# Convolution stage of a decoder layer: two adds for the slot sum, a root on ScalarE for the norm, both gate halves in one product

### What is the reference?

```python
x = x + attention(layernorm(x))                      # 16 heads, rotary, causal
x = x + long_conv(ctx, ctx, layernorm(x), taps, D)   # below
x = x + ffn(layernorm(x))                            # below

def long_conv(k, v, q, taps, D):      # 32 groups of head_dim 8, L = 512
    kv = einsum('bhil,bhjl->bijhl', k_, v_)
    y = causal_convolution(kv, taps)                 # by FFT of length 2 L
    return einsum('bijhl,bhil->bjhl', y + kv * D, q_)

def ffn(x):                           # E = 8 experts, DFF = 2048
    router_logits = x @ gate_w.T
    _, sel = top_k(router_logits.sum(axis=0), 2)     # two experts for all rows
    rw = softmax(router_logits[:, sel], axis=1)
    h = gelu(x @ w1[sel] + b1[sel])
    return sum_n rw_n * (h @ w2[sel] + b2[sel])
```

### What was edited?

- The slot sum on VectorE, one reduction over four strided slots, becomes two adds of two contiguous operands: 128 x 1024 (slots 0, 1 with 2, 3), then 128 x 512.
- The integer guess of the inverse root goes. VectorE takes the reciprocal of the variance, ScalarE its square root, and one Newton round follows in place of three. The small VectorE operations of the norm have a second tensor operand in place of an immediate one.
- The two halves of the gate lie side by side, so the high part of the rows is multiplied with both in one product of 16 columns: 8 products in place of 12 for a head. The two halves of the logits are kept apart and are summed by one add at the start of the expert part.

```diff
--- before.py
+++ after.py
@@ -34,7 +34,7 @@
 SCALE = float(HD) ** -0.5
 EPS = 1e-5
 MAGIC = float(0x5F3759DF)
-NEWTON, ACT_NEWTON = 12, 15
+NEWTON, ACT_NEWTON = 12, 5
 MASKED = -1.0e30
 
 
@@ -759,7 +759,8 @@
 
         ident = sb("conv_ident", [P, P])
         gate_rows = sb("gate_rows", [CI, C])
-        gateT_hi, gateT_lo = sb("gateT_hi", [P, KT, CI], F32R), sb("gateT_lo", [P, KT, CI], F32R)
+        gate_both = sb("gate_both", [P, KT, 2 * CI], F32R)
+        gateT_hi, gateT_lo = gate_both[:, :, 0:CI], gate_both[:, :, CI:2 * CI]
         ctx_rows, res_rows = sb("ctx_rows", [P, C]), sb("res_rows", [P, C])
         mid_rows = [sb(f"mid_rows{i}", [P, C]) for i in range(2)]
         q_rows = sb("q_rows", [P, C])
@@ -770,13 +771,14 @@
         pairs = [sb(f"pairs{i}", [P, KT, PAIR]) for i in range(2)]
         kv_hi, kv_lo = ([sb(f"kv_{w}{i}", [P, KT, PAIR], F32R) for i in range(2)] for w in ("hi", "lo"))
         terms = [sb(f"terms{i}", [P, KT, TERM]) for i in range(2)]
-        acc = sb("acc", [P, KT, P])
+        acc = sb("acc", [P, KT, 2 * P])
         zT_hi, zT_lo = sb("zT_hi", [P, KT, P], F32R), sb("zT_lo", [P, KT, P], F32R)
 
         stats, mean_var = sb("conv_stats", [P, 2, 6]), sb("conv_mean_var", [P, 2, 2])
         var_eps, rstd, newt = sb("conv_var_eps", [P, 2]), sb("conv_rstd", [P, 2]), sb("conv_newt", [P, 2])
         minus_mean, shift = sb("minus_mean", [P, 2]), sb("shift", [P, 2])
         half_var, three_halves = sb("half_var", [P, 2]), sb("three_halves", [P, 1])
+        inv_var, eps2, minus_one, minus_half = (sb(nm, [P, 2]) for nm in ("inv_var", "eps2", "minus_one", "minus_half"))
 
         psum = [ctx.enter_context(nc.psum_tensor(f"conv_bank{i}", [P, 512], F32)) for i in range(8)]
         y_bank = (psum[0:2], psum[2:4])
@@ -882,18 +884,17 @@
 
                 done, base = S["newton_done"], (step.n + 1) * ACT_NEWTON
                 act.wait_ge(S["guess_done"], step.n + 2)
+                act.activation(rstd[:], inv_var[:], ACT.Sqrt).then_inc(S["root_done"], 1)
+                act.wait_ge(S["root_done"], step.n + 2)
                 act.activation(newt[:], rstd[:], ACT.Square).then_inc(done, 1)
-                for i in range(3):
-                    act.wait_ge(done, base + 5 * i + 1)
-                    for w in range(2):
-                        act.activation(newt[:, w:w + 1], newt[:, w:w + 1], ACT.Identity, bias=three_halves[:],
-                                       scale=half_var[:, w:w + 1]).then_inc(done, 1)
-                    act.wait_ge(done, base + 5 * i + 3)
-                    for w in range(2):
-                        act.activation(rstd[:, w:w + 1], rstd[:, w:w + 1], ACT.Identity, scale=newt[:, w:w + 1]).then_inc(done, 1)
-                    act.wait_ge(done, base + 5 * i + 5)
-                    if i < 2:
-                        act.activation(newt[:], rstd[:], ACT.Square).then_inc(done, 1)
+                act.wait_ge(done, base + 1)
+                for w in range(2):
+                    act.activation(newt[:, w:w + 1], newt[:, w:w + 1], ACT.Identity, bias=three_halves[:],
+                                   scale=half_var[:, w:w + 1]).then_inc(done, 1)
+                act.wait_ge(done, base + 3)
+                for w in range(2):
+                    act.activation(rstd[:, w:w + 1], rstd[:, w:w + 1], ACT.Identity, scale=newt[:, w:w + 1]).then_inc(done, 1)
+                act.wait_ge(done, base + 5)
                 for w in range(2):
                     ins = act.activation(shift[:, w:w + 1], minus_mean[:, w:w + 1], ACT.Identity, scale=rstd[:, w:w + 1])
                 ins.then_inc(S["shift_done"], 1)
@@ -925,7 +926,7 @@
                 if last:
                     at = last.n if isinstance(last.n, int) else act.snap(last.n)
                     act.wait_ge(S["logits_done"], last.n + 1)
-                    act.activation(logits[:, bass.ds(at * CI, CI)], logit_bank[:, 0:CI], ACT.Copy).then_inc(S["logits_out"], 1)
+                    act.activation(logits[:, bass.ds(at * 2 * CI, 2 * CI)], logit_bank[:, 0:2 * CI], ACT.Copy).then_inc(S["logits_out"], 1)
                 if out:
                     ge(act, S["z_turned"], out.n)
                     norm_apply(step, 1, z_rows[:], out_rows[:], S["out_normed"])
@@ -954,12 +955,14 @@
                 dve.memset(view(t[:], 8 * P + 64, [[TERM, KT], [1, 64]]), 0.0).then_inc(S["terms_zeroed"], 1)
             dve.wait_ge(S["gate_turned"], 1)
             src = z_bank[:, 0:KT * CI].rearrange("p (k e) -> p k e", k=KT)
-            dve.tensor_copy(gateT_hi[:], src).then_inc(S["gate_split"], 1)
+            dve.tensor_copy(gateT_hi, src).then_inc(S["gate_split"], 1)
             dve.wait_ge(S["gate_split"], 1)
-            dve.tensor_tensor(gateT_lo[:], src, gateT_hi[:].bitcast(F32), ALU.subtract).then_inc(S["gate_split"], 1)
+            dve.tensor_tensor(gateT_lo, src, gateT_hi.bitcast(F32), ALU.subtract).then_inc(S["gate_split"], 1)
             dve.memset(mean_var[:], 0.0).then_inc(S["norm_cleared"], 1)
             dve.memset(three_halves[:], 1.5).then_inc(S["norm_cleared"], 1)
-            dve.wait_ge(S["norm_cleared"], 2)
+            for const, value in ((eps2, EPS), (minus_one, -1.0), (minus_half, -0.5)):
+                dve.memset(const[:], value).then_inc(S["norm_cleared"], 1)
+            dve.wait_ge(S["norm_cleared"], 5)
             dve.wait_ge(S["terms_zeroed"], 4)
 
             def norm_stats(h, w, rows):
@@ -982,17 +985,12 @@
                         dve.wait_ge(stats_chain[0], front.n * 2 + 2)
                     if tail:
                         dve.wait_ge(stats_chain[1], tail.n * 2 + 2)
-                    dve.tensor_scalar(var_eps[:], mean_var[:, :, 1], EPS, None, ALU.add).then_inc(chain, 1)
-                    dve.tensor_scalar(minus_mean[:], mean_var[:, :, 0], -1.0, None, ALU.mult).then_inc(chain, 1)
-                    dve.tensor_scalar(half_var[:], mean_var[:, :, 1], EPS, -0.5, ALU.add, ALU.mult).then_inc(chain, 1)
-                elif n == 1:
-                    dve.wait_ge(chain, base + 3)
-                    dve.tensor_scalar(newt[:].bitcast(I32), var_eps[:].bitcast(I32), 1, None,
-                                      ALU.logical_shift_right).then_inc(chain, 1)
+                    dve.tensor_tensor(var_eps[:], mean_var[:, :, 1], eps2[:], ALU.add).then_inc(chain, 1)
+                    dve.tensor_tensor(minus_mean[:], mean_var[:, :, 0], minus_one[:], ALU.mult).then_inc(chain, 1)
                 else:
-                    dve.wait_ge(chain, base + 4)
-                    dve.tensor_scalar(rstd[:].bitcast(I32), newt[:].bitcast(I32), -1.0, MAGIC,
-                                      ALU.mult, ALU.add).then_inc(S["guess_done"], 1)
+                    dve.wait_ge(chain, base + 2)
+                    dve.tensor_tensor(half_var[:], var_eps[:], minus_half[:], ALU.mult).then_inc(chain, 1)
+                    dve.reciprocal(inv_var[:], var_eps[:]).then_inc(S["guess_done"], 1)
 
             def products(h, lb):
 
@@ -1024,8 +1022,10 @@
                 if tail:
                     dve.wait_ge(S["terms_done"], tail.n * 4 + 4)
                     ge(dve, S["acc_turned"], tail.n)
-                    rows = view(terms[tail.parity][:], 0, [[TERM, KT], [1, P], [P, 4]])
-                    dve.tensor_reduce(acc[:], rows, AX.X, ALU.add).then_inc(S["acc_done"], 1)
+                    t = terms[tail.parity][:]
+                    dve.tensor_tensor(acc[:], t[:, :, 0:2 * P], t[:, :, 2 * P:4 * P], ALU.add).then_inc(S["acc_folded"], 1)
+                    dve.wait_ge(S["acc_folded"], tail.n + 1)
+                    dve.tensor_tensor(acc[:, :, 0:P], acc[:, :, 0:P], acc[:, :, P:2 * P], ALU.add).then_inc(S["acc_done"], 1)
                 if conv:
                     products(conv, 2)
                 if split:
@@ -1062,7 +1062,6 @@
                     guess(step, 0)
                 if front or tail:
                     guess(step, 1)
-                    guess(step, 2)
 
             conv_schedule(body)(dve)
 
@@ -1107,8 +1106,8 @@
                 if last:
                     pe.wait_ge(S["z_lo_done"], last.n + 1)
                     for k in range(KT):
-                        ins = split_product(pe, logit_bank[:, 0:CI], (zT_hi[:, k, :], zT_lo[:, k, :]),
-                                            (gateT_hi[:, k, :], gateT_lo[:, k, :]), k == 0, k == KT - 1)
+                        pe.matmul(logit_bank[:, 0:2 * CI], zT_hi[:, k, :], gate_both[:, k, :], start=(k == 0), stop=False)
+                        ins = pe.matmul(logit_bank[:, 0:CI], zT_lo[:, k, :], gate_both[:, k, 0:CI], start=False, stop=(k == KT - 1))
                     ins.then_inc(S["logits_done"], 1)
                 if conv:
                     convolve(conv, 2)
@@ -1121,7 +1120,7 @@
 
                     for k in range(KT):
                         t = terms[tail.parity][:, k]
-                        for n, rows in enumerate((t[:, 5 * P:6 * P], acc[:, k])):
```

(18 more changed lines are left out.)

### What does the profiler show before the change?

One profiled execution on the slowest core, in us unless ns is written; L12 is line 12 of the kernel. 1 busy time (PEld: TensorE's weight loads), 2 busy tenths in 40 slices (PEclk: granted clock), 3 DMA queues, 4 the chain that ended last, 5 costly groups with the idle time before them and its releaser, 6 DMA issues. The chain is left out here.

```text
span 2878.6 us, 45268 instructions
## 1 busy us (share of the span) xinstructions
PE 2667.2 (93%) x15112; PEld 2351.8 (82%) x15112; DVE 1489.2 (52%) x2818; ACT 1230.7 (43%) x3142; POOL 758.6 (26%) x770
## 2 busy tenths in 40 slices
PE   6999999999985888888869999999999999999998
PEld 5888888888974888878858888888888888888887
DVE  5777778777756999999942112221122221122211
ACT  4666666666644666666543222222222222222222
POOL 2423333233315766777500000000073000000000
PEclk9999999999977989998979999999999999999999
DMA  6564655646533444444344011111032111011100
GB/s 135 80 102 84 96 95 87 109 79 101 88 64 88 118 117 118 130 124 124 96 160 154 8 51 58 58 58 58 0 131 88 59 58 43 16 58 58 58 15 15
DMA packets 129902, 233.00 MB, mean 81 GB/s; under 512 B 12312, under 2 KB 20792, under 8 KB 129824
## 3 DMA queue, kind: packets, MB, share of 16 engines
q1 hardware_dynamic: 125104, 223.12, 32.3%
q0 software_dynamic: 2560, 8.39, 0.9%
q10 hardware_dynamic: 2160, 0.53, 0.1%
HBM read 131.18 MB, written 50.50 MB: 63 GB/s over the span
## 5 line engine op out<-in xcount | busy, mean ns | idle before, releaser
L1401 DVE TENSOR_TENSOR h_lo<-hid,h_hi 128x512 fp32r<-128x512 f32 x256 | 183.0, 715 | 1075.3 <-ACT h_hi L1339 1075.3
L1335 ACT ACTIVATE hid<-moe_bank,b_cols 128x512 f32<-128x512 f32 x256 | 176.6, 690 | 1021.1 <-PE moe_bank L747 1021.1
L745 PE MATMUL moe_bank<-z_hi,w_hi 128*128 128x512 f32 x1024 | 399.5, 390 | 2.7 <-DVE w_lo L1387 2.7
L746 PE MATMUL moe_bank<-z_lo,w_hi 128*128 128x512 f32 x1024 | 399.3, 390 | 0.0
L747 PE MATMUL moe_bank<-z_hi,w_lo 128*128 128x512 f32 x1024 | 399.1, 390 | 0.0
L745 PE MATMUL moe_bank<-w_hi,h_hi 128*128 128x512 f32 x1024 | 398.5, 389 | 0.1
L747 PE MATMUL moe_bank<-w_hi,h_lo 128*128 128x512 f32 x1024 | 398.4, 389 | 0.0
L746 PE MATMUL moe_bank<-w_lo,h_hi 128*128 128x512 f32 x1024 | 398.4, 389 | 0.0
L745 PE MATMUL conv_bank<-kv_hi,taps_hi 128*128 128x320 f32 (+1 forms) x640 | 220.1, 344 | 89.3 <-DVE terms L1017 88.4
L333 ACT ACTIVATE probs<-attn_bank,neg_max 128x128 f32<-128x128 f32 (+1 forms) x512 | 209.7, 420 | 65.0 <-DVE neg_max L446 64.6
L745 PEld LDWEIGHTS moe_bank<-z_hi,w_hi 128*128 128x128 f32 x1024 | 192.8, 188 | 43.1 <-issue 2.8
(11 more groups left out here) (184 smaller groups left out, 5874.9 us busy)
## 6 DMA issues: line engine op xcount, KB each, us to landing
q_stack<-r_hi SPq DMA_DIRECT2D x64, 256.0 KB, 5.6
k_stack<-r_hi SPq DMA_DIRECT2D x64, 256.0 KB, 5.9
z_hi<-zT_d SPq DMA_DIRECT2D x16, 1024.0 KB, 7.5
z_lo<-zT_d SPq DMA_DIRECT2D x16, 1024.0 KB, 9.4
x_rows<-x_d SPq DMA_DIRECT2D x16, 1024.0 KB, 8.3
x_in<-in_x SPq DMA_DIRECT2D x16, 512.0 KB, 4.5
q_stack<-r_lo SPq DMA_DIRECT2D x32, 256.0 KB, 7.0
k_stack<-r_lo SPq DMA_DIRECT2D x32, 256.0 KB, 7.3
```

The lines of the kernel that those rows point to most:

```text
L745: pe.matmul(out, lhs[0], rhs[0], start=first, stop=False)
L746: pe.matmul(out, lhs[0], rhs[1], start=False, stop=False)
L1335: act.activation(hid[:, j % 2, :], h_bank[j % 4][:], ACT.Gelu_apprx_tanh, bias=b1_cols[:, e, j:j + 1]).then_inc(h_bank_free, 1)
L1401: dve.tensor_tensor(h_lo[:, j % 2, :], hid[:, j % 2, :], h_hi[:, j % 2, :].bitcast(F32), ALU.subtract).then_inc(h_low, 1)
```

### What were the times without the change?

| | before |
|---|---|
| time, median of 3 | 2879.09 us (2878.96 to 2881.1) |
| span of the profiled execution | 2878.6 us |
| PE busy | 2667.2 us (93%) |
| VectorE (DVE) busy | 1489.2 us (52%) |
| ScalarE (ACT) busy | 1230.7 us (43%) |
| GpSimd (POOL) busy | 758.6 us (26%) |

### What happened to the run time?

About level: a run takes 0.49% less time than it did.

The changed kernel took 2867.59 us (median of 5, 2858.44 to 2871.26) against 2879.09 us before, a ratio of 0.9951 with a 95% interval of 0.9935 to 0.9967. It is 11.5 us faster, where 120 us were forecast. The profiled execution took 2859.64 us, its span is 2857.9 us.

What follows compares the result with a forecast made beforehand. VectorE was taken as the convolution's limit, busy 99.59 of 100 us. Saving 3.7 us a step over 32 steps gives 118 us; with a few us from the drain and about two lost, 2879 - 120 = 2759 us, range 2728 to 2802.

Steps and rivals of the forecast that it cites:

- 5.3 us less work on VectorE: Convolution, each step: 1.9 us from the slot sum and 3.4 us from small operations, VectorE falling from 16.9 to 11.6 us.
- a gain of 1.9 us a step: Convolution slot sum: reduction of 3.79 us becomes adds of about 1.2 and 0.6 us, priced at a subtraction's rate.
- what the small VectorE operations save: Convolution norm: integer operations of 1.17 and 2.57 us mostly wait for GpSimd; replacements at about 0.17 us each save 3.4 us.
- a ring of three engines near 12 us: Convolution: VectorE, GpSimd and PE wait on each other, so a step takes 13.2 us and only 3.7 of 5.3 us come.
- a few: Drain: the shorter Newton chain gives a few us.
- The slower outcome that the prediction named, 2901 us: Convolution: reciprocal and half-variance wait for GpSimd, two table swaps a step cost 2.6 us; about 2901 us, slower 0.03.
- The one reload ahead of the experts: Before the experts: reloading ScalarE's table, together with the extra logit sum, costs about two us.

### Why was the prediction wrong?

The prediction was 2759 us: 3.7 us less in each of 32 steps of the convolution, from 5.3 us less work on VectorE. Measured were 2867.59 us. The direction held; the size was a tenth of the forecast. Two steps of the prediction failed: the sum had no term for what the change does to PE's code, which cost 44 us, and it priced two adds as a gain of 1.9 us a step that turned out a loss (17 us in all). A third, what the small VectorE operations save, was put too high.

**A term that the sum lacked: the place of PE's code, about 44 us.** This is the main cause of the measured outcome: with the loop put back to where it lay, the changed kernel is 58 us faster than the kernel before (2823.32 against 2881.45 us), and as it stands only 11.5. The gate part takes 80 instructions out of PE's program ahead of the expert loop, and the loop comes to lie elsewhere. From then on its instructions are fetched again in each round: 101 packets of 16 KB in the instruction queue, 38 before, which is 63 more, 9 in each of 7 rounds. The Trainium skill's page "Runtime: NRT & Kernel Launch", section "Instruction fetch mechanics", says that instructions come in 16 KiB blocks and that a taken branch whose target is outside the current window of two blocks forces a fetch of the target block before execution goes on. The packet size and the waits at the head of the rounds agree. The window of two blocks does not: the kernel before branches back to the same loop, one round of which is some 1,600 matmuls and weight loads, and after 1632 us its trace has no packet in this queue. At the head of a round PE stands, and then runs at a lower clock:

```profile
1595.46 0.49 PE L745 MATMUL moe_bank<-z_hi,w_hi 128*128 128x512 f32 x1 [0.79 <-issue]
1597.92 0.50 PE L746 MATMUL moe_bank<-z_lo,w_hi 128*128 128x512 f32 x1 [1.96 <-issue]
```

```profile
1598.00:1600.00 2.00, 2.00 (x7) 1.61 (x8) 0.00 (x0) 0.00 (x0) 0.00 (x0) 0.73 1.00 254
1600.00:1602.00 2.00, 2.00 (x7) 1.52 (x6) 0.00 (x0) 0.00 (x0) 0.00 (x0) 0.50 1.00 348
1602.00:1604.00 2.00, 2.00 (x10) 1.63 (x9) 0.41 (x1) 1.33 (x2) 0.00 (x0) 0.92 0.99 364
```

The first fence is PE's timeline at the head of one round of the changed kernel: two waits, of 0.79 and 1.96 us, with "issue" as what ended them. The second is the busy time by stretch right behind it, with the granted clock in the third column from the right: 0.73, then 0.50 of full speed, the lower level of 1.2 GHz, then 0.92. The expert part grew by 37.2 us in the profiled execution; 21.0 us of it are such waits. Behind the waits the clock is at half for about 3.4 us by these stretches, which loses 1.7 us; one of the seven rounds has twice that (0.70, 0.50, 0.50 and 0.59 in the four stretches from 2134 to 2142 us). That is about 13 us in all; the last 3 us are not accounted for. The proof is in two runs. The gate part alone, in the kernel before, made it 42.4 us slower (2923.83 against 2881.45 us). Twenty idle products, 80 instructions, added to the changed kernel ahead of the loop brought the packets back to 38 and the time to 2823.32 us, 44 us less. Only this one shift, of 80 instructions, was tried, so the runs don't show which places of the loop are good ones. That the gate part spares PE 4 products of 12 was worth 2 us at most, since VectorE and not PE set the step.

**The adds were priced as if VectorE were alone: 1.9 us a step forecast as gain, 1.0 us lost by the rows, 0.6 by a run.** The slot sum was one reduction of 3.78 us, and the prediction took 1.2 and 0.6 us for the two adds in its place, from the rate of a subtraction of 1152 elements, which had run while GpSimd was idle. Those lengths are real, but only then. The same adds in the changed kernel, first with GpSimd idle, then in the middle of the stage, there with the next large VectorE instruction:

```profile
1377.52 1.21 DVE L1026 TENSOR_TENSOR acc<-terms 128x1024 f32<-128x1024 f32 x1
1378.76 0.69 DVE L1028 TENSOR_TENSOR acc<-acc 128x512 f32<-128x512 f32 x1
```

```profile
1301.33 2.32 DVE L1026 TENSOR_TENSOR acc<-terms 128x1024 f32<-128x1024 f32 x1
1303.68 1.67 DVE L1028 TENSOR_TENSOR acc<-acc 128x512 f32<-128x512 f32 x1
...
1306.67 2.12 DVE L1033 TENSOR_TENSOR kv_lo<-pairs,kv_hi 128x1152 fp32r<-128x1152 f32 x1
```

```profile
1299.89 2.67 POOL L862 TENSOR_TENSOR kv_lo<-pairs,kv_hi 128x1152 fp32r<-128x1152 f32 x1
1302.52 2.29 POOL L871 TENSOR_TENSOR pairs<-kT 128x512 f32<-128x512 f32 x1
1304.77 2.82 POOL L873 TENSOR_TENSOR pairs<-kT 128x1024 f32<-128x1024 f32 x1
1307.54 1.84 POOL L875 TENSOR_TENSOR pairs<-kT 128x256 f32<-128x256 f32 x1
```

The third fence is GpSimd over the time of the second. Instructions of the two engines that each have two operands in SBUF held each other up: the add took 2.32 us where it takes 1.21, and GpSimd's product of 512 columns 2.29 us where it took 1.27. By these start times they took turns: GpSimd's `kv_lo` ends at 1302.56 us and the first add 1.09 us later (1303.65), GpSimd's product of 512 columns 1.16 us after that (1304.81), the second add 0.54 us after that (1305.35), the product of 1024 columns 2.24 us after that (1307.59). Each takes about its own short length, counted from the end of the other engine's instruction. The reduction over the same data, with one operand, had run beside GpSimd's pair products and left them at their short lengths. The Trainium skill's "GPSIMD Engine Reference", section "8. Key points", says that GpSimd shares its SBUF interfaces with VectorE and that VectorE instructions with two SBUF inputs contend; these rows agree. In place of 3.78 us the sum took 4.00 us; and with GpSimd's work now drawn out, 4.39 to 6.94 us for the pair products, it ran into VectorE's `kv_lo` too, 1.34 to 2.12 us. With the reduction put back into the kernel with the twenty idle products the time fell by another 17 us, from 2823.32 to 2806.57 us, and GpSimd's pair products to 4.44 us. So the two adds cost time instead of saving it; of the 1.0 us a step that the rows put on them (0.22 in the sum, 0.78 in `kv_lo`) 0.6 came back with the reduction, whose step took 14.75 us against 15.36.

**The small operations: 3.4 us forecast, 2.5 us saved.** The prediction held the integer operations of 1.17 and 2.57 us on two elements for waits for GpSimd's running instruction. That was right: both end with it. It then expected the new two-tensor operations and the reciprocal not to wait, and that failed: `half_var`, the variance times -0.5, takes 1.22 us in the stage and 0.16 us with GpSimd idle. Made by a scalar operation of the old form it took 1.23 us, and the kernel 2824.72 us against 2823.32: the form is no cure. It is the moment of the start that counts. In the trace of the changed kernel all 35 small operations that start with more than 0.2 us of a GpSimd instruction left end 15 to 21 ns after it. The 70 others of the same two-tensor forms start at a boundary between two GpSimd instructions or with GpSimd idle, and take at most 0.16 us. `var_eps`, the variance plus 1e-5, is mostly among these, but not in every step. Here it starts 0.78 us after the start of a GpSimd add and takes until that add ends (906.22 + 1.28 = 907.50 us):

```profile
907.00 0.52 DVE L988 TENSOR_TENSOR conv_var_eps<-conv_mean_var,eps 128x2 f32<-128x2 f32 x1
...
906.22 1.28 POOL L858 TENSOR_TENSOR terms<-terms 128x512 f32<-128x512 f32 x1
```

The reciprocal took 149 to 159 ns in all 35 cases, but it never started with more than 0.07 us of a GpSimd instruction left, so whether it would wait is not shown. VectorE's three operations went from 0.16 + 1.17 + 2.57 = 3.90 us to 1.22 + 0.15 = 1.37 us.

**The step.** This adds up by the mean lengths: 0.22 (sum) + 0.78 (`kv_lo`) - 2.53 (small operations) = -1.53 us, and the step went from 16.87 to 15.36 us, -1.51. The prediction had VectorE at 11.6 us and put the step at 13.2, for what a ring of three engines near 12 us costs; VectorE never got there, it stayed the limit at 99.55 of 100 us, and the question what such a ring costs did not come up. That this allowance of 1.6 us a step hid part of the two wrong prices is luck. That VectorE was the limit, and still is, was right. 31 steps give 47 us, and 11 more come from the fill and the drain, where "a few" had been put.

**The slower outcome that the prediction named, 2901 us.** It asked for two table loads of ScalarE in each step, for the root. The trace shows none in the looped steps: ScalarE takes the root in 0.20 us and the square behind it at once (1300.06 and 1300.30 us). The one reload ahead of the experts (1.28 us), which the prediction counted in, is off the path: ScalarE then waits 5.0 us for VectorE. Its other half, small operations that wait for GpSimd, came true for one of them.

**The sum.** Convolution -58 us by the profile, experts +37 us in the profiled execution. The profiled execution was one of the shorter ones (2859.64 us against a median of 2867.59): the two kernels that fetch the loop again spread over 13 and 15 us (2858 to 2871, 2913 to 2929), those that don't over 3 to 8 us, so in the median the fetches cost more than 37 us, 44 by the kernel with the twenty idle products. In medians of the same comparison: norm and gate, with the reduction kept and the loop in its old place, 2881.45 - 2806.57 = 75 us gained; the two adds 17 us lost; the place of the loop 44 us lost. No run has the norm alone. The forecast of 120 us had 61 from the adds (1.9 in 32 steps) and 109 from the small operations, less 51 for the ring. So of the 109 us that were missing, 44 are the place of the code, and the rest is the convolution, where the price of the adds is the largest error.

### What carries over to other kernels?

A long loop on PE can depend on how many instructions lie ahead of it: 80 fewer cost 42 to 44 us here, in a part that the change did not touch. When a change makes an untouched part slower, compare the packets of the instruction queues first, and look for waits on "issue" at the head of the rounds; a few idle instructions in front of the loop are a cheap test, and here they were the repair. A VectorE instruction is priced from a row in which GpSimd was doing what it will do beside the new one, not from a row in which it was idle. Replacing a one-operand reduction by two-operand adds beside a busy GpSimd can lose on both engines, though each add alone is faster.

### What did the runs show of the hardware?

- Small VectorE operations on two elements per partition wait by when they start and not by their form: in the changed kernel all that start while a GpSimd instruction has more than 0.2 us left take until it ends (1.22 us for `half_var` with a tensor operand; 1.23 us with immediates in its place, and in the kernel before once 2.65 us beside a GpSimd instruction of 2.71 us); started as one ends, they take 0.15 us.
- VectorE and GpSimd instructions with two operands in SBUF each ran one after the other and not side by side: an add of 1024 columns took 2.32 us, of which the last 1.09 us after GpSimd's instruction had ended, against 1.21 us with GpSimd idle.
- Idle PE of about 3 us at the head of a round cost more than itself: behind it the granted clock was at half for about 3.4 us, and once for about 6.8 us.
- PE ran at a granted clock of 1.00 through the middle of the convolution after the change (2.4 GHz), at a mean of 0.90 before, when it stood 2.75 us in each step for VectorE; now its waits for VectorE there are at most 1.0 us long.
